# An eleventh embedding table picked by TensorE, with a ring of two gathered tiles instead of three

## The edit

Slot 14 (table 13) joins the second picked group, which then has four tables, and leaves the first gathered batch, which then has two slots. The ring has two tiles. Where two raw tables used the third ring slot, they now use the second; the eleventh table is one more piece to load and split, so the pieces' numbers move by one in the first phase, and piece 7 is split ahead of the second group's one-hots. The ids of the first phase are spread for eleven tables, in six banks, the last half full, so the four matmuls that write only bank 5 are put ahead of the spreading.

```diff
-PICKED = [[(9, 4, 4)], [(1, 7, 3)], [(2, 9, 2), (23, 1, 1)]]
+PICKED = [[(9, 4, 4)], [(1, 7, 3), (14, 1, 1)], [(2, 9, 2), (23, 1, 1)]]
...
-BATCHES = [(0, 7, 3), (3, 1, 4), (12, 4, 4), (19, 3, 3), (10, 8, 3)]
+BATCHES = [(0, 7, 2), (3, 1, 4), (12, 4, 4), (19, 3, 3), (10, 8, 3)]
...
-RING = 3
+RING = 2
...
             def spread_ids():
+                for g in range(4):
+                    nc.tensor.matmul(ps[:, 5, g * P:(g + 1) * P], ident16[:], ident16[:], start=True, stop=True)
...
-                    if i % 2:
+                    if i % 2 or i == NX - 1:
                         last.then_inc(s_spread, 1)
-                for g in range(4):
-                    last = nc.tensor.matmul(ps[:, 5, g * P:(g + 1) * P], ident16[:], ident16[:], start=True, stop=True)
...
                     split_piece(6)
+                    split_piece(7)
                 one_hot(n, 1, range(VQ))
                 if n == 0:
-                    split_piece(7)
                     split_piece(8)
                     split_piece(9)
+                    split_piece(10)
                 one_hot(n, 2, range(VQ))
                 if n == 0:
-                    split_piece(10)
                     split_piece(11)
+                    split_piece(12)
...
-            for b in range(NX // 2):
+            for b in range((NX + 1) // 2):
                 act.wait_ge(s_spread, b + 1)
-                copy(ids_wide[:, 2 * b:2 * b + 2, :].rearrange("p i s -> p (i s)"), ps[:, b, :]).then_inc(s_wide0, 1)
+                count = min(2, NX - 2 * b)
+                copy(ids_wide[:, 2 * b:2 * b + count, :].rearrange("p i s -> p (i s)"), ps[:, b, 0:count * NS]
+                     ).then_inc(s_wide0, 1)
```

More of the change, by code:

```diff
@@ L627, in _ @@
                 if n == 0:
-                    split_piece(12)
                     split_piece(13)
+                    split_piece(14)
                     dve.wait_ge(s_lo, PIECES)
@@ L743, in _ @@
                 if n == 0:
-                    split_piece(12)
+                    split_piece(13)
                 empty_products(act, copy, S, T0, 2)
@@ L748, in _ @@
                 if n == 0:
-                    split_piece(13)
+                    split_piece(14)
                 if n > 0:
```

## The program it belongs to

```python
e = jnp.stack([tbl_0[ids[:, 0]], ..., tbl_25[ids[:, 25]]], axis=1)      # (2048, 26, 128)
combined = jnp.concatenate([dense[:, None, :], e], axis=1)              # (2048, 27, 128)
interactions = jnp.einsum('bfd,bgd->bfg', combined, combined)
z = jnp.concatenate([dense, interactions[:, triu_i, triu_j]], axis=1)   # 351 pairs
h = jnp.concatenate([z, dense], axis=1)
h = jnp.maximum(h @ W_top1 + b_top1, 0.0)                               # 607 -> 512
h = jnp.maximum(h @ W_top2 + b_top2, 0.0)                               # 512 -> 256
y = h @ W_top3
```

## Where the time went without the edit

| | before |
|---|---|
| time, median of 3 (range) | 401.84 us (401.37 to 402.16) |
| the profiled execution's own time | 401.99 us |
| its span | 400.2 us |
| TensorE matmul busy | 336.2 us (84%) |
| VectorE busy | 216.0 us (54%) |
| ScalarE busy | 109.6 us (27%) |
| GpSimd busy | 279.0 us (70%) |
| chain that ended last | GpSimd 69%, issue 20%, TensorE 5%, DMA 2% |

### Profiler output for the unedited kernel

The page is one execution under the profiler, slowest core; times in us unless marked ns, Lnnn a source line. Parts: engine busy times, 40 slices in busy tenths (PEclk is TensorE's granted clock), DMA queues, the critical chain, the costliest instruction groups (busy, mean ns, idle before and its releaser), DMA issues.

```text
span 400.2 us, 10136 instructions
## 1 busy us (share of the span) xinstructions
PE 336.2 (84%) x4266; PEld 327.0 (82%) x4266; DVE 216.0 (54%) x374; ACT 109.6 (27%) x216; POOL 279.0 (70%) x263
## 2 busy tenths in 40 slices
PE   3386589998999789999999599989999599999074
PEld 2386579998999789998999599988999599999064
DVE  2789649835684337835683347635783347633110
ACT  4541532223212321223222222233122231233011
POOL 5878777777777777777777778777877777770000
PEclk9999869999999989999999989999999989999668
DMA  8964353342334133333334223332333323211200
GB/s 232 261 164 120 101 178 116 84 125 67 93 95 121 55 94 93 75 117 94 91 74 123 70 73 103 83 104 91 93 79 112 93 58 95 64 54 44 61 10 1
DMA packets 42051, 38.65 MB, mean 97 GB/s; under 512 B 31188, under 2 KB 33364, under 8 KB 42006
## 3 DMA queue, kind: packets, MB, share of 16 engines
q1 hardware_dynamic: 32535, 21.05, 19.0%
q0 software_dynamic: 8192, 16.79, 15.4%
q10 hardware_dynamic: 1279, 0.16, 0.3%
HBM read 32.39 MB, written 5.59 MB: 95 GB/s over the span
## 4 chain that ended last, share of the span: by engine, by line
POOL 69%; issue 20%; PE 5%; DMA 2%; SPq 2%; DVE 0%; ACT 0%; POOLq 0%; ACTq 0%
POOL arrived L363 69%; PE ps L445 3%; SPq L275 1%; PE ps L438 1%; DMA ids_all<-in_ids_dram 1%; DMA arrived<-in_tbl_dram,ids_all 1%; DMA z_scratch<-prod 1%; SPq L267 1%; PE ps_tr L423 1%; PE ps L476 1%; DMA pairs_f<-z_scratch 0%; POOLq L116 0%; DVE h L563 0%; ACT h L679 0%; DVE prod L244 0%
## 5 line engine op out<-in xcount | busy, mean ns | idle before, releaser
L363 POOL DMA_INDIRECT arrived<-in_tbl_dram,ids_all x256 | 278.2, 1087 | 79.9 <-issue 77.7
L405 PE MATMUL ps<-onehot,table 125*128 125x256 f32 x1280 | 158.6, 287 | 13.2 <-DVE table L551 8.8
L405 PEld LDWEIGHTS ps<-onehot,table 125*128 125x128 f32 x1280 | 156.6, 195 | 14.1 <-DVE table L551 13.7
L540 DVE TENSOR_SCALAR onehot<-ids_wide,vocab_f 125x768 fp32r<-125x768 f16 (+1 forms) x192 | 130.3, 679 | 27.4 <-PE ps L405 12.1
L438 PE MATMUL ps<-cols 128*52 128x52 f32 x2048 | 56.4, 217 | 5.7 <-issue 4.4
L438 PEld LDWEIGHTS ps<-cols 128*52 128x52 f32 x2048 | 53.7, 132 | 8.8 <-issue 5.9
L237 DVE COPY cols<-ps_tr 128x384 f32<-128x384 f32 (+1 forms) x40 | 24.5, 613 | 65.0 <-PE ps_tr L423 64.8
L423 PE MATMUL ps_tr<-ident,arrived 128*128 128x128 f32 x272 | 41.6, 292 | 18.1 <-DMA arrived<-in_tbl_dram,ids_all 12.8
L445 PE MATMUL ps<-pairs_t,w 120*128 120x256 f32 (+1 forms) x288 | 42.5, 294 | 16.0 <-DVE pairs_t L558 16.0
L445 PEld LDWEIGHTS ps<-pairs_t,w 120*128 120x128 f32 (+1 forms) x288 | 38.3, 199 | 17.9 <-DVE pairs_t L558 17.9
L423 PEld LDWEIGHTS ps_tr<-ident,arrived 128*128 128x128 f32 x272 | 33.0, 149 | 20.1 <-DMA arrived<-in_tbl_dram,ids_all 13.6
(11 more groups left out here) (43 smaller groups left out, 94.2 us busy)
## 6 DMA issues: line engine op xcount, KB each, us to landing
z_scratch<-prod SPq DMA_DIRECT2D x64, 84.5 KB
ids_wide<-ids_scratch SPq DMA_DIRECT2D x7, 640.0 KB, 4.0
arrived<-in_tbl_dram,ids_all POOLq DMA_INDIRECT x256
raw_a<-in_tbl_dram SPq DMA_DIRECT2D x4, 448.0 KB
arrived<-in_r_dense_features_dram SPq DMA_DIRECT2D x16, 64.0 KB, 2.6
raw_b<-in_tbl_dram SPq DMA_DIRECT2D x2, 448.0 KB
raw_d<-in_tbl_dram SPq DMA_DIRECT2D x2, 448.0 KB
arrived<-in_tbl_dram SPq DMA_DIRECT2D x2, 448.0 KB
```

What stands on the lines that cost most here:

```text
L363: pool.indirect_dma_start(arrived[:, T % RING, a, :], None, tables[f], bass.IndirectOffsetOnAxis(ids_all[:, T, f:f + 1], 0)).then_inc(s_ro ...
L405: last = nc.tensor.matmul(group_half(k, x), table[0:VP, FIRST_OF[k] + x, part, q * D:(q + 1) * D], onehot[0:VP, e % OH, x, :], start=(q == ...
L540: nc.vector.tensor_scalar(onehot[0:VP, e % OH, 0:count, :], ids_wide[0:VP, FIRST_OF[k]:FIRST_OF[k] + count, :], vocab_f[0:VP, q:q + 1], No ...
```

## Measured

The edit saved 0.87% of the run time.

| | before | after |
|---|---|---|
| time, median of 7 runs each, same chip | 402.16 us | 399.21 us |
| lowest to highest | 401.37 to 403.47 us | 397.31 to 400.5 us |
| ratio, 95% interval | | 0.9913 (0.9887 to 0.9939) |
| the profiled execution's own time, its span | 401.99, 400.2 us | 397.31, 395.5 us |

By the ratio the change makes the kernel 0.9% faster, 3.5 us; the medians are 3.0 us apart. The profiled execution after is the fastest of its seven, so its 4.7 us of span overstate the gain.

What follows compares the result with a forecast made beforehand. GpSimd's gathers paced the kernel before; TensorE, at 42.9 us a phase, would after. Picks at 66.3 plus six phases (257.4) plus 33.8 put the last turn at 357.5 instead of 361.1 us, 3.6 off: 398.2 us, range 394.5 to 402.5.

Steps and rivals of the forecast that it cites:

- TensorE's phase of 42.9 us: TensorE's own work per phase: 41.2 us before, plus 1.95 for 16 one-hot products, minus 0.28 for two transposes.
- The first phase: One more table split on VectorE (1.2 us) and picked (1.95 us): second phase's picks start 2 us later, 66.3 us.
- The gathers: GpSimd's gathers per phase: two fewer in each tile pair, 30 at 1.39 us, 41.6 us instead of 44.4.
- The ring's margin: Two-tile ring: gathers and landing need 44.0 us, the turn needing the second tile comes 47 us later; 3 us spare.
- The slower outcome near 405 us: Ring's 3 us insufficient: gathers at 1.55 us, two tiles need 48.9 us, phases wait about 1 us; chance of slower 0.15.
- The tail: Work behind the last second-tile turn: stays as before, that turn coming at 357.5 instead of 361.1 us.

Runs made afterwards that it cites:

- control: Changed kernel, ring still two, low parts of the last two picked tables left out and their high part multiplied twice: 399.37 us, ratio 0.9901 to the kernel before.

## Review

### Why the prediction was right, and where its terms were off

The time was forecast at 398.2 us and is 399.21; a gain of 0.9% was forecast and measured.

**Main cause: TensorE no longer waits for gathered rows, and pays for it with picks.** The prediction said that GpSimd paced the kernel with 32 gathers a phase and that, with 30, TensorE's own work becomes the limit. Measured: TensorE's waits for gathered rows fell from 12.8 to 1.1 us, and the alternation of 41.6 and 46.4 us, whose long half also ran at a granted clock of 0.96, became 42.9 us with one phase of 43.3. When sixteen gathers a tile were kept and everything else changed, the kernel took 421.37 us beside 403.91 for the kernel before: the removed gathers carry the gain. When the eleventh table was left out of the picks but not gathered either, it took 385.01 us and 40.96 us a phase: a phase is shorter by just the 1.95 us of the added products, which are now on the path and eat most of what the removed gathers would give. With a ring of three tiles TensorE waited for no gathered row after the first phase, or in a second profile for 0.38 us at the last turn, and the phases still took 42.86 to 42.92 us: its own work is the limit.

**TensorE's phase of 42.9 us: right.** It was put together from the undisturbed phase before (41.2 us), 16 products at 0.12 us (1.95) and two transposes less (0.28). The phases after are 42.88 to 42.93 us, but for one of 43.33.

**The first phase: 2 us forecast, none seen.** It was to end 2 us later, for the extra split and picks. In the profile the second phase's picks start at 63.16 us instead of 64.32. The extra work went into waiting time: the third group's picks start at 37.29 us (37.23 before) although one more table is split and picked ahead of them. That the start is earlier is not shown: one kernel profiled twice had it at 64.39 and 65.79 us, and two variants with the same splits and picks in the first phase at 64.45 and 64.60, as before the change.

**The gathers: 41.6 us a phase was too little.** The forecast took 30 times the mean of the kernel before, 1.39 us. Measured is 1.44 us, 43.2 us a phase, because the second group's one-hots, now of four tables, come every 0.96 us and a gather takes two of them, 1.92 us instead of 1.45. Without the eleventh pick the gathers went back to 1.39 us. So the gathers need about 0.3 us a phase more than TensorE's 42.9 instead of 1.3 us less: the two are nearly level, and the gathers lose their lead until TensorE waits for them again at the end (0.69 us).

**The ring's margin: 3 us forecast, none left at the end.** With two tiles in the ring, gathers wait until the tile two before has been turned; the forecast needed 44.0 us for the gathers of two tiles and a landing, and had 47 from a first tile's turn to the turn that needs the second. From that turn (308.10 us in the last pair of tiles) it is 46.8 us, near the 47. But the gathers begin 1.8 us after it, at 309.92, because GpSimd is still busy with the tile before until 309.61, and with the landing they need 45.6 us (until 355.56). TensorE waits 0.69 us. In this execution no gather waited for a turn, so the wait comes from the gathers' own pace; the closest that the ring came was at the start of the third, fifth and seventh tiles, whose gathers began 0.4 to 0.6 us after the turns that they needed. In a control with a ring of two whose second phase began 1.3 us later, GpSimd did wait for a turn at the fifth tile, 1.25 us for the usual 0.30. The control took 399.37 us and the same kernel with a ring of three 397.57: the ring takes back perhaps 1 to 2 us of the gain, where the sum had nothing. In the kernel before, a ring of two alone cost 4.9 us, but there through two pauses of GpSimd whose cause is open. The slower outcome near 405 us, with gathers at 1.55 us each, did not come: they needed 1.44 us.

**The tail: unchanged but for 0.9 us.** The last second-tile turn is at 355.61 us where 357.5 was forecast. Behind it, TensorE's products in the last dense layers ran slow for longer after the wait of 10.5 us for the last pairs. After:

```profile
379.89 0.84 PE L445 MATMUL ps<-dense_t,w 128*128 128x256 f32 x3
380.53 2.12 PE L445 MATMUL ps<-pairs_t,w 120*128 120x256 f32 x9
382.45 0.84 PE L445 MATMUL ps<-dense_t,w 128*128 128x256 f32 x3
```

Before:

```profile
385.56 0.84 PE L445 MATMUL ps<-dense_t,w 128*128 128x256 f32 x3
386.19 1.80 PE L445 MATMUL ps<-pairs_t,w 120*128 120x256 f32 x9
387.84 0.52 PE L445 MATMUL ps<-dense_t,w 128*128 128x256 f32 x3
```

The same three products take 0.84 us or 0.52, and in the kernel before they are back at 0.52 one block of twelve products earlier.

So the total came out right partly by luck: the first phase was charged 2 us too much, while the gathers and the tail were charged too little and the ring nothing.

### What to carry to other kernels

Where two engines pace a kernel in turn, moving work from one to the other gains only down to the point where both need the same: take the undisturbed phase of the engine that receives the work, from a phase in which it hardly waits, and add the price there. Do not take the mean duration of the other engine's instructions as fixed: see in the timeline what runs beside them, and whether the change makes that longer. A buffer that nobody waits for in one profile can be waited for in the next execution: here its margin was 0.4 to 0.6 us at the start, less than the scatter of the first phase, so count the margin of each use and not that of an average phase.

### What the runs showed of the hardware that was not expected

GpSimd's gathers keep step with VectorE's one-hots. The gathers start every 1.25 us alone, every 1.45 us while one-hots of three tables run back to back (0.72 us apart), and every 1.92 us while one-hots of four tables come every 0.96 us: two one-hots a gather in both cases. The Trainium skill's page "SBUF — State Buffer" (section "SBUF: two separate sides") says that GpSimd cannot write descriptors for its DMAs while VectorE runs an operation that holds the port pair they share. The trace agrees in that gathers lengthen from 0.94 to 1.62 us under one-hots; that the port is the reason was not tried by itself, nor whether the one-hots hold it.

A wait for gathered rows can cost TensorE more than its length. After 3.71 us of idle time, seven transposes took 1.75 us where they take 0.98 at full clock, and the whole phase had a granted clock of 0.96, between the two levels of 1.2 and 2.4 GHz in the mean, and 1.5 us more busy time for the same instructions. A wait of 0.37 us left the clock at 1.00. In between, the length of the wait alone does not decide: in the kernel with eleven tables picked and sixteen gathered, a phase with a wait of 2.17 us had a clock of 0.96 and 1.6 us more busy time (43.14 for 41.56 us), one with a wait of 2.78 us had 1.00 and no more.

In both kernels that gathered sixteen tables with a ring of two, GpSimd paused for 2.1 to 2.3 us after the first gather of the eighth and of the fifteenth tile, with no releaser in the profile; no kernel with fifteen gathers or a ring of three did.
